# One more wait per group in GpSimd's indirect transfers: waits ahead of more chunks

### What is the reference?

```python
def _L0_gnn_ref(x, edge_index, edge_attr, W1, b1, W2, b2):
    src, dst = (edge_index[0], edge_index[1])
    tmp = jnp.concatenate([x[dst], x[src], edge_attr], axis=1)
    h = jax.nn.relu(tmp @ W1 + b1)
    msg = h @ W2 + b2
    return jax.ops.segment_sum(msg, dst, num_segments=N_NODES)

def _L1_gnn_ref(features, src, dst, W, b):
    ...
    msg = features[src] * ci[src][:, None]
    agg = jax.ops.segment_sum(msg, dst, num_segments=n) * cj[:, None]
    ...
def _L2_gnn_ref(x, edge_index, W, b):
    row, col = (edge_index[0], edge_index[1])
    ...
    agg = jax.ops.segment_sum(norm[:, None] * x[col], row, num_segments=n)
    return jax.nn.relu(agg @ W.T + b)

def _L3_gnn_ref(h, edge_index, edge_attr, distances, ...):
    gate = jax.nn.silu(edge_attr @ W1.T + b1) @ W2.T + b2
    ...
    msg = gate * h[dst] * (cw * mj)[:, None]
    agg = jax.ops.segment_sum(msg, src, num_segments=N)
    ...
x = _layernorm(x + _L0_gnn_ref(x, edge_index, edge_attr_32, ...), axis=-1)
x = _layernorm(x + _L1_gnn_ref(x, src, dst, L1_gnn_W, L1_gnn_b), axis=-1)
x = _layernorm(x + _L2_gnn_ref(x, edge_index, L2_gnn_W, L2_gnn_b), axis=-1)
x = _layernorm(x + _L3_gnn_ref(x, edge_index, edge_attr_40, ...), axis=-1)
```

### Which lines change?

`RESTS` holds 2 and 4 in place of 2 alone, which is read by the loops of pass 0 and of `scatter_pass`: GpSimd there also waits ahead of chunk 4 until the transfers of chunk 3 have landed. In pass 1, whose chunks are 0, 1 and 2, the condition becomes `if c:`, so that GpSimd waits ahead of chunks 1 and 2.

```diff
-RESTS = (2,)
+RESTS = (2, 4)
...
@@ pass1, gather
                     if behind:
                         pool.wait_ge(gat[c], g * (16 * CT))
                         pool.nop(nofuse=True)
-                    if c in RESTS:
+                    if c:
                         pool.wait_ge(gat[c - 1], (g + 1) * 16 * CT)
                         pool.nop(nofuse=True)
```

### Where does the old version spend its time?

How to read it: one execution, slowest core, us unless ns; L and a number is a source line. 1 busy time by engine, 2 the same in 40 slices (tenths; PEclk the granted TensorE clock), 3 DMA queues, 4 the chain that set the end, 5 groups by cost and what they waited for, 6 DMA issues and landing times. The chain is left out here.

```text
span 17340.3 us, 291123 instructions
## 1 busy us (share of the span) xinstructions
PE 11572.3 (67%) x64352; PEld 9579.5 (55%) x64353; DVE 8767.9 (51%) x19588; ACT 3869.4 (22%) x10408; POOL 11087.8 (64%) x11400
## 2 busy tenths in 40 slices
PE   6777777777666666665777666666754446666666
PEld 6777777777544444444555555555643335555555
DVE  4666666666677666664111444444432234444444
ACT  1111111111222222222444111111122223333331
POOL 4777777777545555555666777777546777777773
PEclk9999999999866666665555555555555555555555
DMA  5444444444211111112333332223223333333331
GB/s 125 95 94 95 94 95 95 95 95 94 52 41 43 45 45 44 45 45 74 110 110 110 89 83 83 81 79 85 69 77 92 92 92 90 85 91 88 87 89 51
DMA packets 1579142, 1406.93 MB, mean 81 GB/s; under 512 B 987004, under 2 KB 1445903, under 8 KB 1574658
## 3 DMA queue, kind: packets, MB, share of 16 engines
q1 hardware_dynamic: 601532, 636.68, 14.0%
q0 software_dynamic: 410000, 462.80, 10.7%
q10 hardware_dynamic: 567508, 306.27, 6.4%
HBM read 984.49 MB, written 420.17 MB: 81 GB/s over the span
## 5 line engine op out<-in xcount | busy, mean ns | idle before, releaser
L1767 POOL DMA_INDIRECT order<-l_msg,l_uring x6250 | 6073.8, 972 | 2640.4 <-issue 1756.8
L551 POOL DMA_INDIRECT l_rows<-btab,l_sd x3125 | 3005.7, 962 | 1374.9 <-issue 1080.9
L1916 PEld LDWEIGHTS ps<-l_ordb,l_ohs 128*128 128x128 f32 x15040 | 3263.8, 331 | 313.8 <-issue 313.8
L1916 PE MATMUL ps<-l_ordb,l_ohs 128*128 128x49 f32 x15040 | 3385.4, 415 | 0.0
L1093 POOL DMA_INDIRECT l_rows<-y,l_sd x1875 | 1820.2, 971 | 1631.5 <-DMA l_sd<-in_sd 822.7
L692 PE MATMUL ps<-l_rhs,l_lhs 64*128 x6250 | 1422.0, 424 | 786.0 <-DVE l_rows L628 476.9
L692 PEld LDWEIGHTS ps<-l_rhs,l_lhs 64*128 64x128 f32 x6250 | 1350.9, 328 | 847.4 <-issue 847.4
L1914 PE MATMUL ps<-l_none 1*128 1x490 bf16 x752 | 438.0, 582 | 1975.8 <-DVE l_ohs L1799 1158.7
L1075 ACT ACTIVATE l_adj<-ps 128x588 f16<-128x588 f32 x1260 | 784.5, 665 | 2640.3 <-PE ps L1322 2633.0
L707 PEld LDWEIGHTS ps<-l_ohe,l_hid 128*128 128x128 f32 x6250 | 1342.8, 332 | 34.6 <-ACT l_hid L737 22.1
L707 PE MATMUL ps<-l_ohe,l_hid 128*128 128x32 f32 x6250 | 1359.8, 402 | 0.5 <-ACT l_hid L737 0.5
(11 more groups left out here) (317 smaller groups left out, 15894.2 us busy)
## 6 DMA issues: line engine op xcount, KB each, us to landing
l_ordb<-order SPq DMA_DIRECT2D x752, 250.0 KB
l_dstb<-ids SPq DMA_DIRECT2D x250, 600.0 KB
order<-l_msg,l_uring POOLq DMA_INDIRECT x6250
order<-l_zero ACTq DMA_DIRECT2D x125, 775.0 KB
l_eat<-in_ea40P SPq DMA_DIRECT2D x625, 120.0 KB, 2.1
gates<-l_made ACTq DMA_DIRECT2D x625, 120.0 KB
l_gin<-gates SPq DMA_DIRECT2D x125, 600.0 KB
l_rows<-btab,l_sd POOLq DMA_INDIRECT x3125
```

The source lines that it names most:

```text
L551: pool.indirect_dma_start(rows[:, t, :], None, d["btab"], bass.IndirectOffsetOnAxis(ap=sd[:, t, 0:1], axis=0)).then_inc(gat[c], 16)
L1767: pool.indirect_dma_start(d["order"], bass.IndirectOffsetOnAxis(ap=uring[:, t:t + 1], axis=0), msg[:, t, :], None).then_inc(sc[c], 16)
L1916: done = t.matmul(red[b % 2][:, ds(slots[k], MW)], ohs[b][:, k, :], ordb[b][:, k, 0:MW], start=False, stop=False, skip_group_check=True)
```

### How long did it take before?

| | |
|---|---|
| median of 3 runs | 17360.93 us |
| lowest and highest | 17342.1, 17363.06 us |
| the profiled execution's own time | 17342.1 us |
| its span in the trace | 17340.3 us |
| GpSimd (POOL) busy | 11087.8 us, 64% |
| TensorE busy | 11572.3 us, 67% |
| VectorE busy | 8767.9 us, 51% |
| ScalarE busy | 3869.4 us, 22% |
| indirect gathers of pass 0 (L551) | 3125, mean 962 ns |
| indirect gathers of pass 1 (L1093) | 1875, mean 971 ns |
| indirect scatters of passes 2 and 3 (L1767) | 6250, mean 972 ns |

### What happened to the run time?

New time over old: 1.0405, so slower.

The changed kernel takes 18061.18 us (median of 4 runs, 18046.67 to 18073.42) against 17362.0 us, a ratio of 1.0405 (95% interval 1.0387 to 1.0423): slower by 699 us, where 558 us was forecast, and above the top of the range, 17990 us. The profiled execution took 18105.4 us, 44 us above the median, so the pieces read from its trace add up to 763 us and not to 699.

The account below looks back on a forecast made before the run. GpSimd was taken to bound pass 0, pass 2 past its first 40 groups and most of pass 3. Sum: 250 + 143 + 165 = 558 us on 17361 us; predicted 17920 us, between 17820 and 17990 us, slower with chance 0.94.

Parts of the forecast that it names:

- nothing hidden to win back: GpSimd's gaps without a rest are already all 0.30 us, so the added rests recover no time.
- Pass 1 at 0 us: Pass 1: the added rest costs GpSimd some 2 us a group, but it waits 6.6 us for the ids; 0 us.
- The first 40 groups of pass 2 at 0 us: Early pass 2: GpSimd waits up to 4.52 us a group for ScalarE, more than a rest's 1.68 us; nothing added.
- The price of a rest: A rest turns a 0.30 us gap into about 2.30 us in pass 0, 1.98 us in passes 2 and 3.
- Pass 0 at 250 us: Pass 0, bound by GpSimd: 125 x 2.00 = 250 us, all on the path.
- The early groups of pass 3 at about 22 us: Part of pass 3's 165 us; the prediction gave the first 40 groups no figure of their own.
- 165 us for all of pass 3: Pass 3: some 90 groups fully bound by GpSimd and about 20 half bound, 165 us.

### Why the prediction had the direction right and the size too small

**The cause of the slowdown.** A rest is the wait, ahead of a chunk, until the five transfers of the chunk before have landed. GpSimd bounds pass 0 and most of passes 2 and 3: it issues transfers 0.30 us apart and waits for little but its own rests. The second rest of each group, ahead of chunk 4, adds its length to the group. The trace of the profiled execution (763 us longer) shows 292 us more in pass 0, 192 us in pass 2 and 277 us in pass 3, and 2 us in pass 1; by the medians the kernel took 18061 us in place of 17362 us, 699 us more, where 558 us was forecast. That part of the forecast was right, and so was its claim that there is nothing hidden to win back: the gaps without a rest stayed at 0.30 us and the issues themselves at 0.96 to 0.97 us (in pass 0 their mean was 0.962 us before, and 0.954 to 0.965 us in all other runs).

**Pass 1 at 0 us: right.** With the added wait in pass 1 alone the kernel took 17369.0 us against 17365.2 us, a ratio of 1.0003 (0.9993 to 1.0012). GpSimd's wait for the ids there fell from 822.7 to 586.7 us.

**The first 40 groups of pass 2 at 0 us: right** (4 us). The forecast held that GpSimd waits for ScalarE there anyway. Its waits ahead of chunks 0 and 1 fell from 0.74 + 4.17 us to 0.30 + 1.67 us a group, which pays for the new gap of 2.90 us.

**The price of a rest: this step failed.** The prediction took the added rest to cost what the old one does, 2.00 us a group in pass 0 and 1.68 us in passes 2 and 3. Measured, a group grew by 2.34 us in pass 0, by 2.22 us in the late groups of pass 2 (the last 85 of 125) and by 2.63 us in those of pass 3. A rest ends when the last transfer of the chunk before it has landed, and that isn't the same for each chunk. The kernel before already showed it: chunk 3 landed 1.80 us (pass 0), 1.61 us (pass 2) and 2.03 us (pass 3) behind the end of its issue, chunk 1, for which the old rest waits, 1.58, 1.24 and 1.21 us. Landing plus about 0.75 us is the gap, in the changed kernel too: chunk 3 lands there in 1.78, 1.68 and 2.15 us, and the gaps ahead of chunk 4 are 2.53, 2.46 and 2.93 us. By that rule the forecast would have been, for a gap of 0.30 us without a rest, (1.80 + 0.45) x 125 + (1.61 + 0.45) x 85 + (2.03 + 0.45) x 85 = 281 + 175 + 211 = 667 us, and 689 us with the 22 us forecast for the early groups of pass 3, against the 699 us measured. The rule was tried on three other placements: with rests ahead of chunks 2 and 3 it gave 18100 us and the kernel took 18120 us; ahead of chunks 1 and 2 it gave 18230 us and the kernel took 18223 us, with a gap of 4.31 us in pass 0 where 4.3 us was expected; with a single rest, ahead of chunk 4 in place of chunk 2, it gave 17490 us and the kernel took 17465 us. A flat price would have left the last one at 17362 us.

**What makes chunk 3 land late.** In pass 3 SyncE issues the 600 KB load of the gates, and in pass 2 the 400 KB load of the source embeddings, 1.9 and 2.0 us (medians of the late groups) before GpSimd has issued chunk 3. With only these loads cut to one tile of 25 the gaps ahead of chunk 4 fell from 2.46 and 2.93 us to 2.01 and 2.11 us and the changed kernel from 18061 to 17965 us. A late group is then 1.69 and 1.74 us longer than before the change, close to the 1.68 us forecast. The forecast was short by 141 us, and these loads account for some 96 of them. With the reads of the order table cut to a tenth instead, which took away more bytes, the kernel took 18067 us and the gaps stayed. That each DMA engine takes turns between its queues, as the Trainium skill has it ("DMA: Bandwidth & Descriptors", section "SWDGE vs HWDGE vs iDMA"), is not seen at work here: SyncE's load and GpSimd's transfers are on different queues, but in the microsecond at 336 GB/s all but 0.6 of the 87% was SyncE's, and GpSimd's last transfer moved only as the load ended. No run looked at the turns themselves. What is shown is that the transfer is late when such a load runs just then.

**Pass 0 at 250 us: 42 us short.** The new gap is 2.53 us where 2.30 us was forecast, some 28 us; the old one grew from 2.32 to 2.36 us, 5 us; and the gathers took 0.965 us in place of 0.962 us, 10 us. The last part belongs to this one execution: in two other kernels with the same pass 0 (those with thin loads) the gathers took 0.958 and 0.960 us and pass 0 grew by 279 and 283 us. Why chunk 3 lands 0.22 us later than chunk 1 can be read from the traces, though no run cut the traffic there. In 96% of the groups ScalarE starts an 80 KB store of `esrc` within 2.5 us of the end of chunk 3's issue (median 0.8 us before it). With rests ahead of chunks 2 and 3, or of 1 and 2, this falls to some 5% of the groups, and chunk 3 lands in 1.64 and 1.63 us, as chunk 1 does (1.62 us).

**The early groups of pass 3 at about 22 us: too low** (55 us). The forecast had 165 us for all of pass 3 (its own terms, 90 groups bound and 20 half bound at 1.68 us, give 168 us), which leaves 22 us for the first 40 groups. It leaned on waits of other engines there. GpSimd does wait 2.49 us a group ahead of chunk 0 on average, but seven of the 40 groups wait 11.2 to 12.9 us and the others 0.30 us: only 0.42 us of the 1.88 us a group came back. In the early groups of pass 2, 36 of the 40 waited 4.1 to 4.5 us ahead of chunk 1, and there the slack held.

### What carries over to other kernels?

A wait that is added to an engine which bounds the loop costs its whole length; take that length from the landing time of the very transfers it will wait for, which the trace has even while nobody waits for them, and not from a like wait elsewhere in the loop. Before slack is counted on, compare its median with its mean (0.30 and 2.49 us ahead of chunk 0 in the early groups of pass 3, 4.50 and 4.17 us ahead of chunk 1 in those of pass 2): slack that a few groups hold doesn't pay for a cost that every group has. And where a transfer lands late, ask which large load another queue issues in those two microseconds, not how many bytes move in all.

### What did the runs show of the hardware?

- Transfers that GpSimd issues in the same way, 1.27 us apart, land between 1.21 us and 3.55 us (means) behind the end of their issue, by their place in the group. With a 600 KB load issued 1.6 us ahead of the end of the last issue the gap was 2.99 us, with that load at 24 KB 2.01 us.
- DMA engines that are 31% busy on average over the last 85 groups of pass 3 still lengthened a wait by nearly 1 us a group (2.93 us against 1.98 us); in the single microsecond behind the issue they were 87% busy in the group looked at.
- In pass 0 the late chunks have loads beside them, too. Chunk 2 lands in 2.53 us, with SyncE's 200 KB load of ids issued 0.4 us before the end of its issue (median); with the one rest moved to chunk 4 that load is elsewhere, and chunk 2 lands in 1.64 us. Chunk 0 lands in 3.55 us, with ScalarE's 400 KB load of `l_lhs` issued 1.6 us before; no run moved or cut that one, so its share stays open.
